# Softmax attention: one exponential of 2,048 columns for a key tile's four heads, in place of two of 1,024

## What was changed

For each key tile ScalarE waits for both score pairs and then makes one activation over banks 3 to 6, which counts two on its semaphore. The copy of the maxima follows that activation in the fourth key tile. All waits of TensorE stay as they are; since both counts arrive at once, they now come due when the whole activation has ended.

```diff
@@ -1745,15 +1745,13 @@
                     for kt in range(KT):
 
                         act.wait_ge(pv_ready.sem, pv_ready.at(i, KT * n + kt - 1))
-                        for hp in range(2):
-                            act.wait_ge(sc_ready.sem, sc_ready.at(i, 8 * n + 2 * kt + hp + 1))
-                            act.activation(PT[kt % 2][:, 2 * hp:2 * hp + 2, :], PS[:, 3 + 2 * hp:5 + 2 * hp, :],
-                                           ACT.Exp, scale=DH ** -0.5).then_inc(exp_ready.sem, 1)
-                            if kt == KT - 1 and hp == 0:
-                                if n + 1 < NG:
-                                    max_row_out(i, n + 1)
-                                elif not last:
-                                    max_row_out(i + 1, 0)
+                        act.wait_ge(sc_ready.sem, sc_ready.at(i, 8 * n + 2 * kt + 2))
+                        act.activation(PT[kt % 2], PS[:, 3:7, :], ACT.Exp, scale=DH ** -0.5).then_inc(exp_ready.sem, 2)
+                        if kt == KT - 1:
+                            if n + 1 < NG:
+                                max_row_out(i, n + 1)
+                            elif not last:
+                                max_row_out(i + 1, 0)
                         if kt == 0 and n:
                             values_out(i, n - 1)
                         if kt == 1 and n == 4:
```

## What the kernel has to compute

```python
scale = 1.0 / jnp.sqrt(jnp.asarray(D_HEAD, X.dtype))
h = rmsnorm(X, norm1_w)
q = (h @ wq).reshape(B, S, N_HEADS, D_HEAD)
k = (h @ wk).reshape(B, S, N_HEADS, D_HEAD)
v = (h @ wv).reshape(B, S, N_HEADS, D_HEAD)
scores = jnp.einsum('bshd,bthd->bhst', q, k) * scale
attn = jax.nn.softmax(scores, axis=-1)
ctx = jnp.einsum('bhst,bthd->bshd', attn, v).reshape(B, S, d)
X = X + ctx @ wo
```

## Baseline

| | |
|---|---|
| median of 3 runs | 3707.63 us (3701.16 to 3707.95) |
| the profiled execution | 3705.36 us, its span 3703.6 us |
| TensorE (PE) busy | 2449.7 us, 66% |
| VectorE (DVE) busy | 1558.2 us, 42% |
| ScalarE (ACT) busy | 1242.9 us, 34% |
| attention, 2308 to 2890 us | PE 478 us, DVE 347 us, ACT 294 us busy |
| granted TensorE clock there, by pair of batches | 0.91, 0.98, 0.89, 0.94 |

### Its profile

How to read it: one execution, slowest core, us unless ns; L and a number is a source line. 1 busy time by engine, 2 the same in 40 slices (tenths; PEclk the granted TensorE clock), 3 DMA queues, 4 the chain that set the end, 5 groups by cost and what they waited for, 6 DMA issues and landing times. The chain is left out here.

```text
span 3703.6 us, 52883 instructions
## 1 busy us (share of the span) xinstructions
PE 2449.7 (66%) x17626; PEld 1258.8 (34%) x17627; DVE 1558.2 (42%) x2945; ACT 1242.9 (34%) x2132; POOL 320.6 (9%) x348
## 2 busy tenths in 40 slices
PE   3655564076456685667564466888888679899990
PEld 1333332044222232323222343222222445566660
DVE  2344435022346686568457223656556231111123
ACT  1111111022133464546443532545445521233330
POOL 0000000600310000000000022000000041000006
PEclk9778777599888797888777787999899679999995
DMA  8000000222256534643553265212121012111114
GB/s 247 15 0 0 0 0 0 96 84 85 68 168 113 118 56 97 127 96 72 108 115 63 42 212 155 70 55 56 52 64 28 0 64 95 70 44 45 45 42 139
DMA packets 385409, 278.35 MB, mean 75 GB/s; under 512 B 226400, under 2 KB 360688, under 8 KB 383216
## 3 DMA queue, kind: packets, MB, share of 16 engines
q1 hardware_dynamic: 372592, 241.64, 25.5%
q0 software_dynamic: 12672, 34.62, 3.2%
HBM read 149.63 MB, written 126.39 MB: 75 GB/s over the span
## 5 line engine op out<-in xcount | busy, mean ns | idle before, releaser
L2316 DVE TENSOR_REDUCE R<-PS 128x1 f32<-128x512 f32 x512 | 322.6, 684 | 169.7 <-PE PS L1286 168.3
L1750 ACT ACTIVATE R<-PS 128x1024 f32<-128x1024 f32 x256 | 260.7, 1021 | 236.5 <-PE PS L1301 235.9
L1436 PE MATMUL PS<-EXP,R 128*128 x576 | 274.3, 599 | 0.0
L1286 PE MATMUL PS<-EXP 96*128 96x512 bf16 x512 | 192.5, 417 | 77.6 <-DVE R L2316 49.9
L1176 PE MATMUL PS<-R,EXP 32*32 32x512 f32 x1536 | 184.5, 623 | 64.0 <-DVEq L2262 61.4
L1583 ACT ACTIVATE EXP<-PS 32x512 f32<-32x512 f32 x256 | 150.7, 589 | 182.4 <-PE PS L1161 179.6
L2450 DVE TENSOR_TENSOR R<-R,PS 128x512 f32<-128x512 f32 x72 | 49.5, 687 | 371.8 <-PE PS L1436 371.8
L1161 PE MATMUL PS<-EXP 128*24 128x64 f32 x4096 | 86.0, 248 | 152.8 <-ACT EXP L1574 150.2
L1301 PE MATMUL PS<-EXP 97*128 97x512 bf16 x512 | 159.7, 398 | 30.5 <-DMA EXP<-R 28.7
L1012 PE MATMUL PS<-EXP,WA 128*128 128x512 f32 x320 | 158.7, 656 | 31.1 <-DVE EXP L2054 31.1
L1574 ACT ACTIVATE EXP<-PS 32x512 f32<-32x512 f32 x256 | 150.4, 587 | 65.7 <-PE PS L1140 63.2
(11 more groups left out here) (327 smaller groups left out, 4063.4 us busy)
## 6 DMA issues: line engine op xcount, KB each, us to landing
EXP<-stack SPq DMA_DIRECT2D x384, 64.0 KB, 2.2
qkv<-EXP SPq DMA_DIRECT2D x48, 256.0 KB, 4.3
R<-qkv SPq DMA_DIRECT2D x24, 512.0 KB, 7.3
stack<-EXP SPq DMA_DIRECT2D x64, 192.0 KB, 2.7
xs<-WA SPq DMA_DIRECT2D x5, 2048.0 KB, 16.0
R<-xs SPq DMA_DIRECT2D x80, 128.0 KB, 2.0
ys<-R SPq DMA_DIRECT2D x80, 128.0 KB, 1.7
xs<-WA SPq DMA_DIRECT2D x4, 2304.0 KB, 17.7
```

The costliest lines, as they stand in the source:

```text
L1286: nc.tensor.matmul(PS[:, s % 2, :], lhsT=q[0:SROWS, 0, hh, qt * P:qt * P + P], rhs=q[0:SROWS, 1, hh, :], start=True, stop=True).then_inc(m ...
L1436: last = nc.tensor.matmul(PS[:, bank, :], lhsT=XST[u][:, h, :], rhs=w[:, bass.ds(e, 1), h, :].rearrange("p e n -> p (e n)"), start=h == 0, ...
L1750: act.activation(PT[kt % 2][:, 2 * hp:2 * hp + 2, :], PS[:, 3 + 2 * hp:5 + 2 * hp, :], ACT.Exp, scale=DH ** -0.5).then_inc(exp_ready.sem, 1)
L2316: dve.tensor_reduce(MXS[n % 2][:, s:s + 1], PS[:, s % 2, :], AX.X, ALU.max)\
```

## On the chip

Change in run time: +3.4%.

| | before | after |
|---|---|---|
| median | 3707.79 us (3701.16 to 3710.83, 4 runs) | 3833.81 us (3829.57 to 3835.38, 4 runs) |
| ratio | | 1.0341, 95% interval 1.0323 to 1.0358 |
| span of the profiled execution | 3703.6 us | 3827.8 us |
| first 2300 us: PE busy | 1314.31 us | 1314.12 us |
| granted clock, 2310 to 2890 us | 0.93 | 0.85 |

The kernel became slower by 126 us; 85 had been forecast. All of it lies in the attention stage: up to 2300 us the two traces hold the same work, and behind the stage the last 813.6 us of before answer to the last 813.8 us of after (PE busy 650.06 and 650.47 us there). The stage itself is longer after, to about 3014 us; over the whole of it the granted clock is 0.86.

A forecast was written before the change was run, and what follows sets the result against it. The order of TensorE's instructions was taken to set the pace of the softmax stage. 28 groups paying 2.9 us and four paying about 1 make 85 us more, predicted as 3790 us, range 3760 to 3815.

The forecast's parts named there:

- One exponential of 2,048 columns: ScalarE's merged activation in the softmax stage: estimated at 1.87 us, from 0.597 us for 512 columns and 1.02 for 1,024.
- The 0.15 us added for the end to be noticed: After each merged exponential: about 0.15 us until its end is noticed, making the gap to the next first scores about 2.02.
- From the start of the fourth exponential to the next group's scores: Last boundary of a group: exponential, copy of the maxima and DMA take 3.88 us in place of 1.85, adding 2.03.
- The third tile boundary: Gap from exponential start to the next first score pair grows from 1.11 to about 2.02 us, adding 0.91.
- the last exponential gives 0.5 back: End of a group: the last exponential starts when both score pairs are done, near 7.3 instead of 7.78, 0.5 us off.
- The boundary from tile 0 to tile 1: Gap from exponential start to the next first score pair grows from 1.55 to about 2.02 us, adding 0.47.
- The boundary behind tile 1: TensorE's other work (values, transposes, maxima) already fills about the time of the gap, so nothing was added.
- The sum for one group: Boundary costs less the gain at the last exponential: 2.9 us a group, paid by 28 of the 32 groups.
- In the first group of each pair of batches: Four groups, where the DMA hides behind the output projection: about 1 us each instead of 2.9.
- The other side: If ScalarE's fixed cost set the loop's pace, 128 saved ones would give 22 us, 3686 us; chance of faster 0.03.

## Afterwards

### Why the prediction was wrong: the direction held, the size left out TensorE's clock and the boundaries between pairs

The prediction said slower, 3790 us with 3760 to 3815; the change made it 3833.81 us, 126 us more than before (1.0341, interval 1.0323 to 1.0358).

The main cause is the place of the copy of the row of maxima, which in the change stands behind the whole 2,048-column exponential. The next group's first scores wait for a DMA that starts only behind that copy. With the fused exponentials kept and the copy alone moved ahead of the fourth one, the kernel took 3727.11 us, 1.0039 of before. So 3.0 of the 3.4% (about 111 us) come from the place of the copy within the fused kernel. Those 111 us have two parts, told apart by filling TensorE's wait for the row with seven matmuls whose results are thrown away (3788.29 us, 1.0202 of before): about 50 us is TensorE's lowered clock behind the wait, and 61 us is the wait itself. The kernel after was not run beside the filled one, so the 50 us come from the ratios of the two to their own runs of before; by the intervals of these ratios they are uncertain by some 10 us.

The shares depend on what is undone first. With two exponentials kept as before, and only the copy put behind the second, the kernel took 3756.38 us, 45 us more than before. So the late copy costs 45 us with two exponentials, against its old place between them, and about 111 us with one of 2,048 columns, against the place ahead of it: the copy and the fusing make the loss together. And the 15 us (0.4%) that the fused kernel costs with its copy ahead are a difference: there the row comes early and TensorE's waits for it fall from 28.7 to 3.4 us, while each boundary between pairs of batches takes 6.6 us more.

The points below speak of groups: a group is four heads over four key tiles, 32 in all, and 28 of their periods hold no boundary between two pairs of batches. "Filled" is the kernel with the seven matmuls in the wait.

Point by point:

- **One exponential of 2,048 columns takes 1.87 us.** Right: 1.877 us. The Trainium skill, "ScalarE: Activation LUTs", section "What ACT_TABLE_LOAD costs", gives 186 ns plus 0.833 ns a column for an activation with immediate scale and bias, from which I estimate 1.89 us here; the trace agrees. The 0.597 us for 512 columns that the estimate began from are those of the copy of the values (L1741), not of an exponential; the size came out right all the same. The 0.15 us added for the end to be noticed is shown by no run: the next scores start about 0.05 us behind the end of the exponential (2541.55 against 2539.62 + 1.88 in the filled kernel).
- **From the start of the fourth exponential to the next group's scores 3.88 us in place of 1.85.** Right: 3.80 us (2528.13 to 2531.93), so 1.95 us more.
- **The third tile boundary costs 0.91 us, the last exponential gives 0.5 back.** Right in sum: 0.35 us where the two make 0.41. From the third to the fourth exponential it is 3.18 us after (2524.95 to 2528.13) and was 2.83 us before (2504.95 to 2507.78).
- **The boundary from tile 0 to tile 1 costs 0.47 us.** Wrong, it costs nothing at full clock. The next scores do start later (1.93 us behind the start of the exponential in the filled kernel, 1.55 before), but VectorE works off its maxima in that time, and the tile's second pair of scores follows sooner: from exponential to exponential 3.74 us in both (2549.03 to 2552.77, and 2512.10 to 2515.84 before). The boundary behind tile 1, for which nothing was added, costs 0.07 us (4.96 in place of 4.89).
- **The sum for one group, 2.9 us, holds for 28 groups.** This step failed. It was read from one group at full clock, 15.8 us, and carried over at full clock; the granted clock had no term. In truth the mean group of before is 17.0 us, mostly because the granted clock was low behind 14 of the 29 waits for the row even then (four of the 28 also hold a batch's output transposes, 2.4 us each); after, it is low behind 26 of 29, and the mean is 20.46 us. At full clock the change costs about 2.35 us a group (15.8 to 18.15 in the filled kernel), so 0.55 less than the sum said: 28 x 0.55 = 15 us too much. The lost clock then costs 3.46 - 2.35 = 1.1 us a group more than it did before, 31 us that no term stood for.
- **In the first group of each pair of batches the row's DMA hides, about 1 us for each.** Mis-sized: each of the three boundaries between pairs takes 6.1 us more (29.6 to 35.7). The kernel with the copy ahead has much the same, 36.2, and the one with two exponentials and the copy behind has 28.3, so this belongs to fusing. At one boundary the trace of the fused kernel with the copy ahead divides 5.0 us as follows. The way from the last group's transpose of the maxima to the output projection takes 10.19 us in place of 8.47: TensorE waits 1.03 us instead of 0.62 for the last exponential, and three bundles of four transposes behind it take 1.02 to 1.12 us each instead of 0.63 to 0.66, since the granted clock is 0.51 there and was 1.00 (the windows below). The projection up to the first scores takes 0.63 us more. From there to the next transpose of the maxima it is 2.6 us more, and 1.28 us of that is the load of the exponential's table, which stood in ScalarE's idle time before and stands between scores and exponential now; TensorE then waits 1.91 us for the exponential, and behind that wait its clock is 0.50. So the lowered clock has a part in this term too. The timeline of before has it behind the last copies, that of the fused kernel with the copy ahead behind the scores that end a wait of 13.23 us:

```profile
2596.27 1.28 ACT L1750 ACT_TABLE_LOAD   x1
```

```profile
2627.92 1.28 ACT L1754 ACT_TABLE_LOAD   x1 [13.23 <-PE PS L1301]
```

```profile
2592.00:2596.30 4.30, 1.93 (x12) 1.22 (x12) 0.87 (x5) 1.22 (x3) 0.00 (x0) 1.00 0.46 136
```

```profile
2609.10:2614.10 5.00, 3.25 (x12) 2.06 (x12) 0.88 (x5) 0.60 (x2) 0.00 (x0) 0.51 0.34 100
2631.10:2636.50 5.40, 5.36 (x16) 1.15 (x17) 1.98 (x3) 1.88 (x1) 0.00 (x0) 0.50 0.00 0
```

The first window is before's, the other two are those of the fused kernel with the copy ahead (length, busy time of PE, PEld, DVE, ACT and POOL, then granted clock, DMA share, GB/s). The load is not needed for the loss: no table is loaded at the third boundary, and after takes 6.4 us more there too (27.58 to 33.97), at a granted clock of 0.85 over the period in place of 1.00. The same page and section of the Trainium skill give about 1283 ns for the load; the trace agrees.

- **The other side, ScalarE's saved fixed costs setting the time (3686 us).** Rightly put low. ScalarE's exponentials took 20 us less (260.7 to 240.3), and the kernel became slower all the same.

The books: the forecast was 85 us (on 3708 that makes 3793, which was rounded to 3790), minus 15 for the overestimated group, plus 31 for the clock, plus some 23 for the pair boundaries and the two ends of the stage, makes 124 us, the difference of the spans. The boundaries' share is read from traces and was not tested by a run of its own. Why the clock fell behind some waits of 0.9 us and not behind others of the same length is open, and so is how the 23 us divide between the clock, the table and the rest.

That the clock is the cause of the slow matmuls, and not the loads that run beside them, is shown by the filled wait: same 105 GB/s, clock 1.00 in place of 0.56, eight value matmuls in 1.06 us in place of 1.94. The Trainium skill, "TensorE: Matmul & The Clock Gate", section "HAM oscillation — how this bites in real kernels", describes the same pattern: a matmul loop that waits for a DMA at each step falls back to the low clock at each step. The waits there are about 3 to 5 us. The traces here agree on the pattern, and here a wait of 2.36 us was enough in most groups.

### What to carry to other kernels

Merging two instructions saves a fixed cost on one engine but moves what stood between them: look first at what used to slip into the gap, above all if a DMA hangs on it, and move it ahead of the merged instruction. Here that took back 3.0 of the 3.4%, and still no fused kernel was faster than the one before. A wait that TensorE gets before a burst of work is to be priced twice, by its length and by the matmuls behind it at the lower clock; here the second price was nearly as high as the first (about 50 and 61 us). And take the period of a loop as the mean over all its rounds, with the granted clock of each, not from one clean round.

### What the hardware showed that was not expected

- Work of no use made the kernel faster: seven matmuls of 0.24 us each in TensorE's wait for the row of maxima, in 28 of 32 groups, took 1.4% off (about 3838, by the ratio, to 3788 us). Behind that wait the granted clock was 1.00 in the group shown, where it had been 0.56.
- With the wait for the row at 0.9 us (before) the granted clock of the next 6 us was under 0.9 behind 14 of 29 waits, with 1.8 us (two exponentials, copy behind) behind 23 of 29, with 2.36 us (after) behind 26 of 29.
- The load of an activation table moved by itself with the form of the code: 1.28 us, three times, once at the head of the stage and at two of the three boundaries between pairs, from ScalarE's idle time to the place between scores and exponential.
